# Recurrence over tokens in chunks of seven steps, with the warm-up in two buffers of its own

## The diff under test

Chunks have seven steps instead of four, so a load is 3.5 MB and a store 1.75 MB, each record run of 7 KB (before 4 KB) and each output run of 3.5 KB (before 2 KB), and the pass has 56 chunks instead of 98. The warm-up has 14 steps in two chunks instead of 16 in four. Its chunks go to buffers 2 and 3, and the pass's chunks 0 and 1 are loaded to buffers 0 and 1 with no wait on the warm-up. As seven is odd, the PSUM bank of a step now goes by the chunk's number too.

```diff
-CS = 4
+CS = 7
-WARM = 16
+WARM = 14
@@ Pass.loads
-                return self.p * ((CHUNKS - b + 3) // 4) + 2 + whole(q, b, 4)
+                return self.p * ((CHUNKS - b + 3) // 4) + 1 + b // WCH + whole(q, b, 4)
@@ bodies
-                    body(ps, q, q % 4)
+                    body(ps, q, (q + (WCH if ps.warm else 0)) % 4)
@@ sync: body
-                        if ps.warm or (isinstance(ps.p, int) and starts):
+                        if ps.warm or (isinstance(ps.p, int) and starts and q + d < WCH):
+                            pass
+                        elif isinstance(ps.p, int) and starts:
                             at_least(sp, z_psum, HALVES * CS * (ps.base + (0 if starts else q + d - 3)))
@@ turn_in, the V y matmul and the sigmoid
-z_bank[h][k % 2]
+z_bank[h][(CS * k4 + k) % 2]
@@ tensor and vector: the bank of the turned y
-                        use = (k - 1) % 2
+                        use = (CS * k4 + k - 1) % 2
```

More of the change, by code:

```diff
@@ L830, in turn_in @@
                 for i in range(2):
-                    nc.tensor.matmul(z_bank[h][k % 2][:, 128 * i:128 * i + 128], xr[k4][:, 2 * h + i, k, C:REC],
+                    nc.tensor.matmul(z_bank[h][(CS * k4 + k) % 2][:, 128 * i:128 * i + 128], xr[k4][:, 2 * h + i, k, C:REC],
                                      identity[:, :], is_transpose=True, start=(i == 0), stop=False, skip_group_check=True)
@@ L846, in body @@
                             at_least(pe, y_ready, HALVES * step + h - 1)
-                            nc.tensor.matmul(z_bank[h][k % 2][:, 0:HC], v_aT[:, :],
+                            nc.tensor.matmul(z_bank[h][(CS * k4 + k) % 2][:, 0:HC], v_aT[:, :],
                                              y[:, (par * CS + k - 1) % (2 * CS), HC * h:HC * h + HC],
@@ L884, in body @@
                         act.wait_ge(z_psum, idx + 1)
-                        nc.scalar.activation(y[:, par * CS + k, HC * h:HC * h + HC], z_bank[h][k % 2][:, 0:HC],
+                        nc.scalar.activation(y[:, par * CS + k, HC * h:HC * h + HC], z_bank[h][(CS * k4 + k) % 2][:, 0:HC],
                                              ACT.Sigmoid, bias=c_col[:, :], scale=a_col[:, :]).then_inc(y_ready, 1)
```

## What the kernel has to compute

```python
x = x + conv_ref(_ln_c(x), w_q, w_k, w_v, w_o, b_o, rel_bias)     # x: (16, 112, 112, 128)
t = _to_tokens(x)                                                 # (16, 12544, 128)
t = t + ffn_ref(_ln_t(t), W, V, gamma, beta)

def ffn_ref(x, W, V, gamma, beta):
    Wx = jnp.einsum('bti,hi->bth', x, W)
    flat = Wx.reshape(B * T, H)
    Wx = ((flat - mean) * jax.lax.rsqrt(var + BN_EPS) * gamma + beta).reshape(B, T, H)
    def step(yt, wx_t):
        yt = jax.nn.sigmoid(wx_t + yt @ V.T)
        return (yt, yt)
    _, ys = jax.lax.scan(step, jnp.zeros((B, H)), jnp.swapaxes(Wx, 0, 1))
    return jnp.swapaxes(ys, 0, 1)
```

## Baseline

| what | value |
|---|---|
| time, median of 3 runs | 5520.65 us (5516.57 to 5521.81) |
| profiled execution | 5517.36 us, span 5515.2 us |
| TensorE busy, of the span | 97% |
| VectorE, ScalarE, GpSimd busy | 77%, 74%, 72% |
| chain that ended last, share of `out<-yo` transfers | 10% |
| loads `xr<-x_rec` | 102 of 2048 KB, median 15.7 us from issue to landing |
| stores `out<-yo` | 98 of 1024 KB, median 11.3 us from issue to landing |

### Profiler output for the unedited kernel

How to read it: one execution, slowest core, us unless ns; L and a number is a source line. 1 busy time by engine, 2 the same in 40 slices (tenths; PEclk the granted TensorE clock), 3 DMA queues, 4 the chain that set the end, 5 groups by cost and what they waited for, 6 DMA issues and landing times. The chain is left out here.

```text
span 5515.2 us, 260286 instructions
## 1 busy us (share of the span) xinstructions
PE 5367.5 (97%) x103687; PEld 4263.6 (77%) x103687; DVE 4222.7 (77%) x8904; ACT 4087.8 (74%) x9010; POOL 3947.2 (72%) x2071
## 2 busy tenths in 40 slices
PE   7999999999999999999999999999999998899987
PEld 5777777777777777777777777777777776788776
DVE  6888888888888888888888888888888887233333
ACT  6777777777777777777777777777777775555554
POOL 5888888888888888888888888888888888000000
PEclk9999999999999999999999999999999999999999
DMA  4555555555555555555555555555555554999998
GB/s 118 160 160 158 158 161 157 157 162 156 157 162 157 158 161 157 159 158 158 161 156 156 163 156 158 160 158 159 157 156 163 157 156 134 373 415 415 401 370 322
DMA packets 544184, 1050.54 MB, mean 190 GB/s; under 512 B 99730, under 2 KB 301442, under 8 KB 544130
## 3 DMA queue, kind: packets, MB, share of 16 engines
q1 hardware_dynamic: 544130, 1049.79, 60.6%
HBM read 522.97 MB, written 314.70 MB: 152 GB/s over the span
## 5 line engine op out<-in xcount | busy, mean ns | idle before, releaser
L307 POOL TENSOR_TENSOR lg<-lg,mx 113x784 f32<-113x784 f32 x1024 | 1547.1, 1511 | 346.8 <-DVE mx L621 345.5
L615 DVE TENSOR_TENSOR lg<-s_bank,bias 113x784 f32<-113x784 f32 x1024 | 993.2, 970 | 585.0 <-PE s_bank L388 520.2
L472 ACT ACTIVATE pT<-p_bank 98x784 f32<-98x784 f32 x1024 | 844.3, 824 | 623.3 <-PE p_bank L372 593.3
L621 DVE TENSOR_REDUCE mx<-lg 113x16 f32<-113x784 f32 x1024 | 993.4, 970 | 56.9
L372 PE MATMUL p_bank<-identity,lg 113*98 113x113 f32 x8192 | 961.8, 260 | 3.7 <-ACT ou L484 2.5
L372 PEld LDWEIGHTS p_bank<-identity,lg 113*98 113x98 f32 x8192 | 839.7, 127 | 93.2 <-issue 55.8
L280 POOL TENSOR_TENSOR rs<-tok_var,minus_half 112x14 f32<-112x14 f32 x261 | 676.2, 2591 | 228.2 <-DVE tok_var L573 216.5
L295 POOL TENSOR_TENSOR acc<-acc,usq 112x896 f32<-112x896 f32 x256 | 744.3, 2908 | 0.0
L885 ACT ACTIVATE y<-bbank,c_col,a_col 128x256 f32<-128x256 f32 x816 | 460.3, 564 | 347.8 <-PE bbank L847 310.8
L954 DVE TENSOR_TENSOR yo<-bbank,xr 128x512 f32<-128x512 f32 x392 | 262.4, 689 | 524.5 <-DMA out<-yo 378.0
L388 PEld LDWEIGHTS s_bank<-kB,qT 32*49 32x49 f32 x32768 | 384.7, 118 | 358.0 <-issue 285.2
(11 more groups left out here) (107 smaller groups left out, 9378.4 us busy)
## 6 DMA issues: line engine op xcount, KB each, us to landing
xr<-x_rec SPq DMA_DIRECT2D x102, 2048.0 KB, 15.7
x_rec<-rec SPq DMA_DIRECT2D x256, 784.0 KB, 5.3
va<-vv SPq DMA_DIRECT2D x1024, 192.0 KB
xs<-in_x SPq DMA_DIRECT2D x256, 392.0 KB, 4.8
rec<-in_x SPq DMA_DIRECT2D x256, 392.0 KB
rden<-rden_rows SPq DMA_DIRECT2D x256, 392.0 KB
out<-yo SPq DMA_DIRECT2D x98, 1024.0 KB, 11.3
va<-vv SPq DMA_DIRECT2D x512, 8.0 KB
```

The lines of the kernel that those rows point to most:

```text
L307: nc.gpsimd.tensor_tensor(lv, lv, mx[d % 2][:, :, None].to_broadcast([QR, NH * GP, N]), ALU.subtract).then_inc(shifted, 1)
L472: nc.scalar.activation(pT[d % 2][:, :].rearrange("p (w n) -> p w n", n=N), p_bank[0:N2, :, :].rearrange("p g (w n) -> p (g w) n", n=64)[:, ...
L615: nc.vector.tensor_tensor(lg[d][:, :, :, :], s_bank[0:QR, :, 0:GP * N2].rearrange("p j (g e) -> p j g e", g=GP), bias[:, :, None, :].to_br ...
L621: nc.vector.tensor_reduce(mx[d % 2][:, :], lg[d][:, :, :, :].rearrange("p j g (h m) -> p (j g h) m", m=N), AX_X, ALU.max).then_inc(max_rea ...
```

## Expected

The prediction took the recurrence to be bound by its transfers. A gain of about 14 us at the start and 2 us from longer runs, less about 6 us at the end, made 10 us off: 5510 us, range 5490 to 5523.

## Measured

The kernel now needs 0.87% less time.

The changed kernel takes 5467.66 us (median of 6 runs, 5466.32 to 5472.23) against 5518.61 us for the kernel before (6 runs, 5501.26 to 5523.06): the ratio is 0.9913, 95% interval 0.9899 to 0.9928. That is 51 us less, where 10 us were forecast; the forecast's range was 5490 to 5523 us. Later sets of the kernel before had medians of 5521.8 us (9 runs) and 5518.7 us (19 runs, 5494.02 to 5528.24), so its times are spread over some 34 us, those of the changed kernel over 6 us. The profiled execution of the changed kernel is one of 5472.23 us, its span 5470.1 us.

The account below looks back on a forecast made before the run.

Parts of the forecast that it names:

- What counts is bytes, and time in which no transfer runs: In the recurrence behind the attention stage: transfers, not TensorE, bind, so only bytes moved and transfer rests set the time.
- the 93 waits for stores: In the recurrence's body: VectorE waits nearly once a chunk for its output buffer's store, read as showing the transfer bound.
- Longer runs: Loads and stores: runs of 7 KB and 3.5 KB may move a little faster than 4 KB and 2 KB; 2 us.
- The bound of 2%: Upper limit put on what the longer runs could gain, at most 2% of some 760 us.
- The hole at the start: Transfers rest 11.5 us while the warm-up computes; filling that, with 2.5 us for fewer warm-up steps, gains about 14 us.
- The end: Last chunks, nothing left to load: 12.5 us longer, less about 6 us as loads end sooner; loss about 6 us.
- The two ways to slower: Transfers running dry half a microsecond in each of 56 chunks (28 us, end 5535 us), or a second pass; slower 0.12.
- second pass: Recurrence repeated if 14 warm-up steps did not converge: some 780 us more, held very unlikely.

## Looking back

### Why the prediction was wrong

**Main cause.** 51 us were gained, from 5518.6 to 5467.7 us, where 10 were forecast, because the recurrence's transfers run faster after the change: 422 GB/s where they ran at 415, and 416 to 421 GB/s in the last third of it, where the kernel before had fallen to 369 with its DMA engines busy the whole time. The forecast took both rates as given. The largest part is the late fall, about 33 us by the windows. It comes in the kernel before from too little output buffering: the kernel before with four output buffers instead of two, and nothing else changed, took 5491.1 us beside 5518.7 us, 28 us less, and held 415 and 410 GB/s in the stretches that had 380 and 369. Chunks of seven steps make the same two buffers hold fourteen steps instead of eight; the wait of VectorE for stores went from 378 us to 203 us. That the longer chunks spare the changed kernel the fall in the same way is inferred from the landings of the stores. Each store lands in sixteen parts; one of them kept its time from issue to landing, and the other fifteen landed ever earlier, until the first of them were near the time of a store that has nothing ahead of it, at some 5100 us in the kernel before, at 5300 us with four output buffers, and at 5340 us in the changed kernel, shortly before its transfers ended. From there each rate fell.

**"What counts is bytes, and time in which no transfer runs": the step that failed.** Bytes at what rate was missing. The fall from 415 to 369 GB/s and the 93 waits for stores both stood in the profile before, and the forecast took the rates as given and the waits as a mere sign of the bound. The kernel before with four output buffers instead of two shows that the buffers at which VectorE waited let the rate fall: with them doubled the waits go, and 410 GB/s stand where 369 stood. The waits alone do not make a fall: the changed kernel has 50 of them in 56 chunks, of the same 4.1 us, at 416 to 422 GB/s. The times of the kernel before spread from 5494 to 5528 us in 19 runs, those of the changed kernel from 5466 to 5472 us; that the fall is smaller in its faster executions is a guess, as its one profile is of an execution of 5517 us.

**Longer runs, priced at 2 us: mis-sized.** Against cut transfers they are worth 17 us. The changed kernel with its transfers cut to runs of 4 and 3 KB and of 2 and 1.5 KB took 5484.5 us; with the loads cut alone 5478.0 us, with the stores cut alone 5473.3 us. That cut makes eight packets of what the kernel before moved in seven and the changed kernel in four, so the change itself gets an estimated three quarters of it, some 13 us; the early rates say nearly the same, 415 against 422 GB/s over some 700 us, 12 us. The packets show why: a 2 KB store packet takes 84.1 ns and a 3.5 KB one 140.5, a 4 KB load packet 159.9 ns and a 7 KB one 274.5. The slope is 37.6 ns per KB for stores and 38.2 for loads, which leaves some 9 and 7 ns on each packet whatever its length. The bound of 2%, some 15 us, which the forecast gave and then did not use, was the better number, though no row stood behind it either. The Trainium skill, "DMA: Bandwidth & Descriptors", section "Why small descriptors are slow (HBM only)", names a fixed overhead for each packet; the trace agrees that a part of a packet's time does not grow with its length, those 7 to 9 ns of packets that take 84 to 275 ns.

**The hole at the start: right in kind and about in size.** 14 us were forecast for the rest of the transfers while the warm-up computes and for the shorter warm-up. With the loads of the first two chunks waiting for the warm-up's end again, the kernel took 5481.9 us, 14 us more than the changed one, with 15 us in which next to nothing moved. That run keeps the shorter warm-up, so it prices the hole alone, for which the forecast had 11.5 us.

**The end: right in kind and about in size.** The drain was forecast 12.5 us longer, with 6 us of that given back by loads that end sooner. In the profiles it is 40 us instead of 25, 15 us longer; what comes back was not measured by itself. The 59 GB/s that the forecast read for the drain were one window of it: the whole drain moved 3.4 MB in 25 us before, some 134 GB/s, and 6.1 MB in 40 us after, 2.8 MB more where 2.4 were forecast.

**The two ways to slower did not come.** Transfers do not run dry between the larger chunks: the DMA share is 1.02 in the body, up to 5420 us. And there is no second pass: 812 sigmoid activations are 14 warm-up steps and 392 steps of one pass, two halves each. The forecast's reason for that, that a sigmoid step shrinks a difference to a quarter or less, left out the matrix V that multiplies the state, so it does not carry the conclusion by itself.

**The sum.** Priced one by one, on different chips and on different kernels and so only roughly, output buffering 28 us, run length some 13 us (the estimate above) and the hole 14 us make 55 us; with 2.5 us for the shorter warm-up, an estimate, 57.5 us. The 51 us measured leave 6.5 us for the longer drain. That the prices add up was not tested. The Trainium skill, "DMA: Bandwidth & Descriptors", section "Rules for kernel authors", asks for transfers of at least 1 MiB for the most bandwidth. Loads of 2 MB and stores of 1 MB were there before; at that size the number of output buffers (28 us) and the length of the runs (17 us) still counted here.

**What stays open.** Why one of the sixteen parts of a transfer trails while the others run ahead, and what slows a 2 KB packet from 84 to 154 ns in the fallen stretch, was not settled. Other variants slow towards the end too, less: the changed kernel to 411 and 401 GB/s after 5410 us, the one with its stores cut to 406 after 5300, the one with both transfers cut to 400. Cutting the transfers did not bring the large fall back. Turning between stores and loads every four and three steps took 5492.6 us, 8 us more than cutting alone, on another chip and not clear of noise. That two buffers of seven steps put the fall off for the same reason as four of four rests on the landings in the traces: a changed kernel with less output buffering was not tried.

### What to carry to other kernels

Where transfers bound a stretch, read the GB/s of each window beside the DMA share: a share of 1.00 at 369 GB/s, in a kernel that elsewhere moves 415, is a loss to be looked for and not a ceiling. An engine that waits for a store in every chunk is a suspect to be tried even when the DMA engines look full; doubling the small output buffers gave 28 us here without a change to the chunks. Look also at how the parts of one transfer land: a first part that lands ever earlier beside a last one that keeps its time (8.2 and 11.1 us behind the issue of a store, 240 us later 4.8 and 11.3) told of the fall before it came. Then price the run length by two packet sizes of the trace, over all packets, before calling it small.

### What the runs showed of the hardware

The busy share of the DMA engines did not tell that they had slowed: 1.03 at 415 GB/s and 1.00 at 369. The sixteen parts of a transfer in one queue need not keep step: in the kernel before, the first and last parts of a store landed 2.9 us apart at 4840 us and 8.5 us apart at 5280 us, and at the bad rate packets of 154 ns stood among those of 84. And a hole of 15 us in the transfers, after which TensorE stood still and began again at half its clock (0.50, 1.2 GHz), cost 14 us in all: the lower clock added nothing that shows, in a body in which TensorE was busy 93 to 94% of the time.
